# Hidden layer split by quarters and a new order of work between attention and experts in a gated transformer block

**Trace summary.** One profiled execution on the slowest core, in us unless ns is written; L12 is line 12 of the kernel. 1 busy time (PEld: TensorE's weight loads), 2 busy tenths in 40 slices (PEclk: granted clock), 3 DMA queues, 4 the chain that ended last, 5 costly groups with the idle time before them and its releaser, 6 DMA issues. The chain is left out here.

```text
span 852.8 us, 35400 instructions
## 1 busy us (share of the span) xinstructions
PE 816.1 (96%) x15738; PEld 595.5 (70%) x15738; DVE 608.7 (71%) x1207; ACT 585.8 (69%) x852; POOL 586.3 (69%) x870
## 2 busy tenths in 40 slices
PE   4899999999999999999999999899999999999997
PEld 3567677677767677676777646677687778777875
DVE  6656788666667675666766368769788788888765
ACT  3755666666665666665766569778678878888884
POOL 7655768565665667575767758889999899978210
PEclk9999999999999999999999999999999999999999
DMA  8312121212112121212100200001101010000000
GB/s 280 116 39 75 40 76 39 75 40 75 45 71 76 39 75 40 76 42 73 46 33 4 101 1 3 1 2 52 51 2 51 2 51 2 2 2 2 15 15 19
DMA packets 12167, 39.37 MB, mean 46 GB/s; under 512 B 1128, under 2 KB 6632, under 8 KB 10992
## 3 DMA queue, kind: packets, MB, share of 16 engines
q1 hardware_dynamic: 11584, 36.31, 12.5%
q10 hardware_dynamic: 432, 0.81, 0.3%
HBM read 36.20 MB, written 0.92 MB: 44 GB/s over the span
## 5 line engine op out<-in xcount | busy, mean ns | idle before, releaser
L981 DVE TENSOR_REDUCE part_max<-psum 112x2 f32<-112x1000 f32 x192 | 230.5, 1201 | 123.9 <-PE psum L1321 123.8
L438 POOL TENSOR_TENSOR q_region<-q_region,ones 128x500 f16<-128x500 f32 x96 | 100.0, 1043 | 144.8 <-ACT q_region L685 144.8
L752 ACT ACTIVATE q_region<-psum 125x1792 f32<-125x1792 f32 x96 | 159.7, 1663 | 44.9 <-PE psum L1321 44.9
L1224 DVE TENSOR_TENSOR q_region<-q_region 128x1024 f16<-128x1024 f32 (+1 forms) x128 | 148.2, 1171 | 52.2 <-ACT q_region L870 51.4
L875 ACT ACTIVATE q_region<-psum,b_fold 128x512 f32<-128x512 f32 (+1 forms) x256 | 151.1, 636 | 38.2 <-PE psum L1321 34.9
L1321 PE MATMUL psum<-q_region 128*128 128x128 f16 (+2 forms) x1728 | 156.8, 249 | 0.1
L1321 PEld LDWEIGHTS psum<-q_region 128*128 128x128 f16 x1728 | 115.1, 98 | 32.4 <-issue 0.8
L870 ACT CAST q_region<-q_region 128x1024 f16<-128x1024 f32 (+1 forms) x128 | 120.1, 938 | 2.0
L1321 PEld LDWEIGHTS psum<-q,q_region 32*125 32x125 f32 x3072 | 105.1, 184 | 0.2
L1321 PE MATMUL psum<-q,q_region 32*125 32x112 f32 x3072 | 104.5, 268 | 0.0
L1428 PE MATMUL psum<-q_region 125*32 125x56 f32 x6144 | 101.9, 215 | 0.0
(11 more groups left out here) (187 smaller groups left out, 1539.3 us busy)
## 6 DMA issues: line engine op xcount, KB each, us to landing
t<-in_ctx_t SPq DMA_DIRECT2D x32, 750.0 KB, 4.2
w_raw<-in_w SPq DMA_DIRECT2D x8, 1024.0 KB, 4.9
x_tm<-in_x SPq DMA_DIRECT2D x4, 224.0 KB, 6.8
x_tm<-in_x SPq DMA_DIRECT2D x1, 896.0 KB, 5.7
squares_s<-in_squares ACTq DMA_DIRECT2D x1, 576.0 KB, 5.2
dense_s<-in_dense SPq DMA_DIRECT2D x1, 512.0 KB, 11.2
out<-x_tm SPq DMA_DIRECT2D x2, 256.0 KB, 2.3
out<-x_tm SPq DMA_DIRECT2D x2, 192.0 KB, 2.5
```

The lines of the kernel that those rows point to most:

```text
L438: T(k16[par][:, keys], k32[par][:, keys], ones32[:, 0:1].to_broadcast([P, KW]), mul).then_inc(k16_done, 1)
L752: nc.scalar.activation(probs[ring][0:KP, :, :], psum[0:KP, 0:STRIPS, 0:QW], ACT.Exp).then_inc(prob_done, 1)
L981: V.tensor_reduce(out=part_max[0:PAIR, st:st + 2, r], in_=psum[0:PAIR, 5:7, 0:KW], axis=AX.X, op=ALU.max).then_inc(max_read, 1)
L1224: V.tensor_tensor(h_lo[par][:, qs, 0:n], h32[par][:, qs, 0:n], h_hi[par][:, qs, 0:n], sub).then_inc(hlo_done, 1)
```

**Old kernel.**

- median of 3 runs: 855.55 us (854.57 to 857.55)
- the profiled execution: 854.57 us, span 852.8 us
- TensorE busy: 816.1 us, 96%
- VectorE busy: 608.7 us, 71%
- ScalarE busy: 585.8 us, 69%
- GpSimd busy: 586.3 us, 69%
- mean granted TensorE clock: 0.998

**Reference program.**

```python
# attention layer, after the attention itself
ff = relu(x @ lin1_w.T + lin1_b) @ lin2_w.T + lin2_b
x  = ln(x + ff, ln3_g, ln3_b)
# gated residual, then 4 layers of
logits = x @ rw + rb;  probs = softmax(logits);  vals, idx = top_k(probs, 2)
vals = vals / vals.sum(-1)
xe = xhat * g[e] + b[e]                         # for each expert e
h  = gelu(xe @ w1[e] + b1[e])                   # 128 -> 512
y  = h @ w2[e] + b2[e]                          # 512 -> 128
x  = sum_e comb[e] * (x + y[e])
```

**Patch.** Three things are changed together. In the expert stage, the cast to the high part and the subtraction for the low part are done one quarter at a time instead of two, and the semaphore counts follow. In the dense layer, TensorE and ScalarE take the pieces in another order: chunk 0 starts one sequence later and its fourth piece comes behind the loop. On GpSimd, two splits of weights, a gap and a norm scale of the router change places; ScalarE does a tanh ahead of a norm; VectorE takes the statistics of the first chunk of the second layer one unit later.

```diff
--- before.py
+++ after.py
@@ -320,7 +320,7 @@
 
         def dense_bank(c, q):
 
-            return q % 2 if c else (7, 5, 6, 7)[q]
+            return q % 2 if c else (5, 6, 7, 0)[q]
 
         def dense_back(c):
 
@@ -611,16 +611,16 @@
             scale(LN_OUTER, 1)
             scale(LN_THREE, 3)
             gaps(0)
+            split_ready(1)
+            split_piece(1, 0)
             weigh_experts(0, 0)
             first_routing(1)
             scale(LN_OUTER, 2)
-            split_ready(1)
-            split_piece(1, 0)
+            split_piece(1, 1)
             first_routing(2)
+            gaps(1)
             scale(LN_OUTER, 3)
-            gaps(1)
             weigh_experts(1, 1)
-            split_piece(1, 1)
             first_routing(3)
 
             def pieces(l, k0, k1):
@@ -783,8 +783,6 @@
                 probabilities(b, 0, par)
                 if b:
                     copy_sums(b - 1)
-                if b == B - 1:
-                    dense_hidden(0, 0)
                 if part == 1:
                     tokens_copy(c, ASK_BANK)
                 if part == 3:
@@ -793,7 +791,7 @@
                     value_copy(b + 1, 1 - par, 0, 1)
                 probabilities(b, 1, 1 - par)
                 if b == B - 1:
-                    dense_hidden(0, 1)
+                    dense_hidden(0, 0)
                 else:
                     value_copy(b + 1, 1 - par, 1, 2)
                     if part == 2:
@@ -807,8 +805,8 @@
 
             for b in range(B):
                 sequence(b, b % 2)
+            dense_hidden(0, 1)
             dense_hidden(0, 2)
-            dense_hidden(0, 3)
             copy_sums(B - 1)
             nc.scalar.activation(gap[:, :], gap[:, :], ACT.Gelu)
 
@@ -832,18 +830,17 @@
 
                 normalise(LN_OUTER, c, lambda t, i: x_tm[:, t, :], y_tm)
 
-            dense_hidden(1, 0)
-            dense_hidden(1, 1)
+            dense_hidden(0, 3)
+            for q in range(FT):
+                dense_hidden(1, q)
+            third_norm(0)
             tokens_copy(CHUNKS - 1, LAST_BANK)
-            dense_hidden(1, 2)
-            dense_hidden(1, 3)
-            third_norm(0)
+            dense_hidden(2, 0)
             second_norm(CHUNKS - 1)
-            dense_hidden(2, 0)
             dense_hidden(2, 1)
-            second_gained(CHUNKS - 1, LAST_BANK)
             dense_hidden(2, 2)
             dense_hidden(2, 3)
+            second_gained(CHUNKS - 1, LAST_BANK)
             outer_norm(0)
             dense_hidden(3, 0)
             third_norm(1)
@@ -862,23 +859,23 @@
                     act.wait_ge(b1_done, l + 1)
                 if not first_use:
 
-                    act.wait_ge(hlo_done, 2 * u - 2)
-
-                def high_part(q):
-
-                    act.wait_ge(gelu_done, u * FT + (q + 2))
-                    nc.scalar.copy(h_hi[par][:, q:q + 2, 0:n], h32[par][:, q:q + 2, 0:n]).then_inc(hhi_done, 1)
+                    act.wait_ge(hlo_done, u * FT - FT)
+
+                def half(q):
+
+                    act.wait_ge(gelu_done, u * FT + (q + 1))
+                    nc.scalar.copy(h_hi[par][:, q, 0:n], h32[par][:, q, 0:n]).then_inc(hhi_done, 1)
 
                 for q in range(FT):
                     k = e * FT + q
                     act.wait_ge(hid_mm, u * FT + (q + 1))
                     nc.scalar.activation(h32[par][:, q, 0:n], bank[q][:, 0:n], ACT.Gelu, scale=1.0 / WS,
                                          bias=b1_fold[l % 2][:, k:k + 1]).then_inc(gelu_done, 1)
-                    if q == 2:
-                        if not first_use:
-                            act.wait_ge(y_mm, u - 1)
-                        high_part(0)
-                high_part(2)
+                    if q == 1 and not first_use:
+                        act.wait_ge(y_mm, u - 1)
+                    if q:
+                        half(q - 1)
+                half(FT - 1)
 
             def group(l, g):
                 f = follower(l, g)
@@ -896,8 +893,8 @@
                             outer_norm(2)
                     if second:
                         if e == 0:
+                            gate(1)
                             outer_norm(CHUNKS - 1)
-                            gate(1)
                         if e == 2:
                             split_xt(2, 2)
                     if l == 0 and g == 2:
@@ -1199,12 +1196,12 @@
                 e_statistics(c, lambda i: y_tm[:, T0[c] + i, :])
 
             dense_residual(0)
+            third_variances(0)
             asked_residual(CHUNKS - 1, LAST_BANK)
-            third_variances(0)
             tile_statistics(CHUNKS - 1)
             token_variances(LN_TWO, CHUNKS - 1)
+            dense_residual(1)
             outer_residual(0)
-            dense_residual(1)
             third_variances(1)
             routing_statistics(0)
             dense_residual(2)
@@ -1218,10 +1215,9 @@
 
             def low_parts(l, g, e):
                 u, par, n = units_before(l, g, e), e % 2, NT[g] * P
-                for i in range(2):
-                    qs = slice(2 * i, 2 * i + 2)
-                    dve.wait_ge(hhi_done, 2 * u + (i + 1))
-                    V.tensor_tensor(h_lo[par][:, qs, 0:n], h32[par][:, qs, 0:n], h_hi[par][:, qs, 0:n], sub).then_inc(hlo_done, 1)
+                for q in range(FT):
+                    dve.wait_ge(hhi_done, u * FT + (q + 1))
+                    V.tensor_tensor(h_lo[par][:, q, 0:n], h32[par][:, q, 0:n], h_hi[par][:, q, 0:n], sub).then_inc(hlo_done, 1)
 
             def accumulate(l, g, e):
 
@@ -1293,7 +1289,7 @@
                             split_xt(p[0], p[2])
                     if second and e == 0:
                         routing_statistics(CHUNKS - 1)
-                    if second and e == 2:
+                    if second and e == 3:
                         e_statistics(f[0], lambda i: y_grp[:, i, :])
                     if g == 0 and 0 < l < LAYERS - 1 and e == 1:
                         copy_b1(l + 1, 6)
@@ -1564,8 +1560,8 @@
                     if c == 0:
                         pe.wait_ge(w_loaded, 16)
                     pe.wait_ge(x2_tr_evac, (2, 2, 3, 4)[c])
-                if k == 3:
-                    pe.wait_ge(ff1_act, 1)
+                if k == 4:
+                    pe.wait_ge(ff1_act, 4)
                 if k >= 6:
                     pe.wait_ge(ff1_act, k - 1)
                 mm(bank[dense_bank(c, q)][:, 0:NT[c] * P], l1_s[:, q * P:(q + 1) * P], f_t[:, late_cols(c)]).then_inc(ff1_mm, 1)
@@ -1623,7 +1619,7 @@
                         asked_features(c, ASK_BANK)
                     value_tiles(b + 1, 1 - par, 0, 2, 4)
                 else:
-                    dense_rows(0, 1)
+                    dense_rows(0, 0)
 
                 scores(b, par, 1)
                 if more:
@@ -1642,7 +1638,7 @@
                     maxima(6)
                 weighted(b, par, 0, par, 2, 4)
                 if not more:
-                    dense_rows(0, 2)
+                    dense_rows(0, 1)
                 if more:
                     pe.wait_ge(v_done, b * GROUPS + (GROUPS + 2))
                     value_tiles(b + 1, 1 - par, 2)
@@ -1656,10 +1652,7 @@
                     maxima(10)
                 weighted(b, par, 1, 1 - par)
                 if not more:
-                    dense_rows(0, 3)
-                if more and not keys:
-                    pe.wait_ge(v_done, b * GROUPS + 2 * GROUPS)
-                    dense_rows(0, 0)
+                    dense_rows(0, 2)
                 if keys:
                     pe.wait_ge(k_done, b * GROUPS + (2 * GROUPS + 1))
                     key_rows(b + 2, par, 1)
@@ -1696,21 +1689,22 @@
                     last = mm(dst, lo, rw_hi[:, cols], False, True)
                 last.then_inc(logit_mm, 1)
 
+            dense_rows(0, 3)
+            dense_out(0)
             dense_rows(1, 0)
-            dense_out(0)
+            dense_rows(1, 1)
+            dense_tokens(0)
+            dense_rows(1, 2)
             project(CHUNKS - 1, LAST_BANK)
-            dense_tokens(0)
-            dense_rows(1, 1)
+            dense_rows(1, 3)
             asked_tokens(CHUNKS - 1, LAST_BANK)
-            dense_rows(1, 2)
-            dense_rows(1, 3)
+            dense_rows(2, 0)
             dense_out(1)
-            dense_rows(2, 0)
             dense_rows(2, 1)
-            asked_features(CHUNKS - 1, LAST_BANK)
+            dense_tokens(1)
             dense_rows(2, 2)
             dense_rows(2, 3)
-            dense_tokens(1)
+            asked_features(CHUNKS - 1, LAST_BANK)
             dense_out(2)
             for q in range(FT):
                 dense_rows(3, q)
@@ -1741,7 +1735,7 @@
                 u, s, par = units_before(l, g, e), l % 2, e % 2
                 if is_int(g, 0):
                     pe.wait_ge(w_split, 2 * EXPERTS * l + (EXPERTS + e + 1))
-                pe.wait_ge(hlo_done, 2 * u + 2)
+                pe.wait_ge(hlo_done, u * FT + FT)
                 if not (is_int(u) and u < 2):
```

**Forecast.** TensorE was taken to bound the expert stage, leaving gains only around the handover. Sum: 855.5 - 0.5 - 1.5 (quarters) + 1.5 (late scale) + 2.5 (late statistics) - 1.5 (removed split, clock) = 856.0 us, range 850.5 to 860.0.

**Effect.** The kernel now needs 0.96% more time.

The kernel after takes 864.9 us (median of 5 runs, 861.63 to 866.07) against 856.03 us for the kernel before in the same series: ratio 1.0096, 95% interval 1.0073 to 1.0119. It is slower: the medians are 8.9 us apart, and the ratio says 8.2 us. That is outside the forecast range. The profiled execution is one of 864.9 us, with a span of 863.1 us and a mean granted clock of 0.991.

The account below looks back on a forecast made before the run.

Parts of the forecast that it names:

- "no difference" as the likeliest case: Whole kernel: time within 0.3% of the kernel before, chance 0.38, against 0.33 for faster and 0.29 for slower.
- the new dense order is neutral within 1 us: Dense layer: its new order of pieces was taken to change the time by no more than 1 us.
- the late statistics cost 2 to 3 us: Handover, statistics at 554.98 us: GpSimd gets them about 4 us later, giving 2 to 3 us more idle TensorE.
- The 2.2 us stall of VectorE that the move removed: Handover: with the statistics moved behind another unit, VectorE no longer stalls 2.22 us there.
- GpSimd's new order makes the last outer norm's scale 1 to 2 us late: Last outer norm: its scale stands behind more GpSimd work and comes 1 to 2 us later.
- the weight split which leaves the chain in front of the last routing pays this back: GpSimd's list: a weight split is gone from behind the scale, entered in the sum as 1.5 us saved with part of the clock.
- part of the lost clock comes back: Handover, 540 to 555 us, granted clock 0.89: part regained, in one 1.5 us saving together with the removed split.
- the quarters are hidden and save 0.5 us at the end and 1 to 2 us elsewhere: Expert stage: ScalarE and VectorE hide the added instructions; 0.5 us saved at kernel end, 1 to 2 us in handover waits.
- The strongest other side in the forecast: Last routing: the removed split closes most of TensorE's 5.1 us of gaps at full clock, time 851 us; no own chance given.

**Why the prediction was wrong.**

The change made the kernel slower, 864.9 against 856.0 us (ratio 1.0096, interval 1.0073 to 1.0119). The forecast was 856.0 us with a range of 850.5 to 860.0 us, and "no difference" as the likeliest case.

**The main cause.** Two reorderings lose, and with these two undone the kernel is back at the time of before: with VectorE's statistics one unit earlier and the order behind the attention loop restored it took 856.45 us, ratio 0.9996 (0.9980 to 1.0012). Together they are worth (1.0096 - 0.9996) x 856 = 8.6 us, and TensorE lost most of it as idle time: 6.78 us in one wait for the low float16 part of the tokens, which the router multiplies, where it had been 2.07 us, and a new wait of 1.74 us behind the loop.

The first of the two is one line: the statistics of the next layer's first chunk are taken one unit later. With this line alone put back the kernel took 859.97 us (ratio 1.0043), a gain of 4.5 us; put alone into the kernel before it makes 861.12 us (ratio 1.0054), a loss of 4.6 us. The second is the order behind the loop. With it alone put back the kernel took 862.37 us (ratio 1.0071), a gain of 2.1 us that the intervals don't separate from nothing; where the line is put back too, it is worth 4.0 us (1.0043 to 0.9996). Each ratio is good to some 1.3 to 2 us, so the split of the 8.6 us between the two is an estimate, their sum is clear of the noise.

The other parts nearly cancel. The quarters alone (cast and subtraction on one quarter of the hidden layer at a time) gain 2.0 us. The kernel with both reorderings undone still has the quarters, GpSimd's new order and the moved first dense piece; it is at a ratio of 0.9996, where the quarters alone are at 0.9976, so the other two cost some 1.7 us together, about as much as the uncertainty.

**The forecast that the new dense order is neutral within 1 us: wrong, and the step that fails most.** It stood in the sum as nothing, without a reason. Alone the order costs 6.6 us (863.87 us, ratio 1.0077, interval 1.0048 to 1.0106), and the kernel after without it takes 859.65 us (ratio 1.0036), 5.1 us less. The traces show two things in it. First, the projection of the last chunk, on which that chunk's norm waits, was put behind two more dense pieces and the transposes, and starts 5.81 us behind the first dense output matmul instead of 3.44 us. ScalarE then reaches the chunk's norm before GpSimd has its scale, stands 2.51 us where it did not stand before, and keeps back the ReLUs behind it, so that TensorE stands 1.74 us. With the order behind the loop restored, the way from the loop's last exponential to the first hidden matmul shrinks from 33.70 to 31.71 us (30.86 us before). Second, the first dense piece had been a filler: it stood in TensorE's wait for the negated maxima, which is 0.23 us with it and 1.29 us without. With that piece alone moved the kernel took 858.91 us, ratio 1.0018 (0.9997 to 1.0039), so that its own price is about 1.5 us and not clearly above nothing.

**The forecast that the late statistics cost 2 to 3 us: right mechanism, too small.** The forecast was that GpSimd gets the statistics about 4 us later and that the norm, the copy of the tokens and the gates hang on it. Counted from the first hidden matmul, they start 44.98 us behind it before (554.98 - 510.00) and 48.63 us after (564.81 - 516.18), 3.7 us later. But the term was mis-sized: 2.5 us in the sum, 4.5 us measured. TensorE's wait for the low part of the transposed tokens grew by 4.7 us, from 2.07 to 6.78 us, more than the statistics were late, and the granted clock fell to 0.87 in the 20 us around it and in the next 20, where the kernel before had 1.00 at 560 to 580 us. The 2.2 us stall of VectorE that the move removed gave nothing back: VectorE stood 5.93 us two units later instead of 2.96 us.

**The forecast that GpSimd's new order makes the last outer norm's scale 1 to 2 us late, and that the weight split which leaves the chain in front of the last routing pays this back: right on the delay, wrong on the balance.** The scale was ready 31.07 us after the first hidden matmul before, 32.89 us after, 1.8 us later. The last chunk's norm on GpSimd still ended 1.6 us sooner (44.88 and 43.30 us after that matmul), and TensorE's longest wait for hidden low parts around it shrank from 1.75 to 0.80 us. But a split now stands in front of the norm of the second chunk, which ended 2.8 us later (15.30 and 18.06 us), and there TensorE has a new wait of 1.66 us. In the first 45 us of the expert stage TensorE is idle for 3.04 us with the quarters alone and for 4.62 us with both named causes undone, a kernel that has GpSimd's new order beside the quarters; without the quarters it is 4.05 us with the late statistics alone and 4.94 us with the whole routing order. So GpSimd's order costs 0.9 to 1.6 us of idle time there, where the forecast had nothing on balance. In the kernel's time it is not resolved: no run has GpSimd's order alone, and the whole routing order put into the kernel before costs 7.2 us, the late statistics alone 4.6 us, a difference about as large as its own uncertainty.

**The forecast that part of the lost clock comes back: wrong.** The mean granted clock of the profiled execution fell from 0.998 to 0.991, and all 23 executions of the kernel after have 0.986 to 0.995.

**The forecast that the quarters are hidden and save 0.5 us at the end and 1 to 2 us elsewhere: right.** Alone they took 854.77 us, 2.0 us less than before (ratio 0.9976, interval 0.9961 to 0.9990). TensorE's last wait went from 1.09 to 0.61 us, which is the 0.5 us. The price per instruction shows and is small: one cast of 1024 columns takes 1.03 us, and one of 512 takes 0.61 us, so two take 0.2 us more where the record of each is counted in full. The Trainium skill says the same in "VectorE: DVE Perf Modes", section on the TRN2 errata: VectorE and ScalarE operations from SBUF pay a fixed extra cost per instruction, and tiles of 512 elements or more make it small. The trace agrees for these sizes. With ScalarE 33.85 us busy in 40 us and TensorE 40.00 us busy, the cost is off the path.

**The strongest other side in the forecast**, that the removed split closes TensorE's 5.1 us of gaps and gives 851 us, did not come: the 3.0 us of gaps ahead of the last routing shrank only to 2.4 us, and the late statistics made 6.78 us of the other 2.07 us.

**What to carry to other kernels.**

- An engine that "stalls" on an early item may be feeding a chain: before an item is moved later on one engine's list, follow what waits for it (here statistics, norm, copy, accumulation, router matmul across three engines), and price it by the slack of that chain and not by the stall that goes away.
- The same holds for what is moved forward: a weight split put earlier on GpSimd's list took the place in front of a norm that TensorE needed, and made a wait of 1.66 us there.
- A matmul that stands in a known wait can be nearly free: here the wait was 0.23 us with it and 1.29 us without. Look at what stood before and behind each moved piece, and keep the start of the longest chain (here the last projection) ahead of work that only has to be done some time.
- A change of several parts is to be timed in parts: here one part gained 2 us and was hidden by two that lost.

**What the runs showed that was not expected.**

- The clock fell without a long idle time, and not in every execution. In the kernel after TensorE stood 0.28, 1.29 and 0.43 us within some 3.5 us, and the granted clock was 0.75 in 470 to 475 us; with nearly the same waits (0.27, 1.28 and 0.43 us) in the kernel in which only the first dense piece was moved, it was 1.00 in the profiled execution. The executions of that kernel fall in two groups: four of 854.8 to 856.6 us with a mean clock of 0.997 to 0.998, and six of 858.7 to 861.7 us with 0.989 to 0.993. In the expert stage the kernel before and the one with only the statistics late have the same three waits (0.78, 0.50 and 1.75 us, 30 to 38 us behind the first hidden matmul), and the clock in the 20 us around them was 0.91 in one and 1.00 in the other. What decides was not found.
- Near 14 us a small VectorE instruction ended when a long one of GpSimd did, in all eleven profiled executions, to within 0.1 us. GpSimd's takes some 3.04 us over 1500 columns. In seven executions a VectorE instruction on 16 columns started 0.2 us behind it and took 2.88 us, and the loop's first exponential started at 49.95 to 51.84 us. In the other four an instruction on 4 columns started 1.5 us behind it and took 1.56 us, and the exponential started at 47.73 to 48.42 us. The code up to there is the same in all; why one ends with the other, and whether the order in which the two engines arrive goes with the program or with the execution, is open. The loop starts 1.7 us later in the profile after than in the one before, which is part of the 10.3 us between these two profiles and belongs to no edit. The timelines of the kernel after (first) and before (second):

```profile
13.60 3.04 POOL L432 TENSOR_TENSOR t_lo<-t,t_hi 128x1500 f16<-128x1500 f32 x1
13.79 2.88 DVE L970 TENSOR_TENSOR rw_lo<-columns_s,rw_hi 128x16 f16<-128x16 f32 x1
```
```profile
13.90 3.04 POOL L432 TENSOR_TENSOR t_lo<-t,t_hi 128x1500 f16<-128x1500 f32 x1
15.41 1.56 DVE L948 TENSOR_SCALAR ln_neg<-mv 112x4 f32<-112x4 f32 x1
```

- The parts don't clearly add up: quarters, dense order and routing order alone are -2.0, +6.6 and +7.2 us, 11.8 us together, where the whole change is 8.2 us. The difference of 3.6 us is about as large as the uncertainty of the four ratios taken together (an estimate from their intervals), so that no effect of one part on another is shown by it.
